# Attention loop of a gated cross-attention block: three banks for scores, two for shifted products, and the maxima's two parts on GpSimd

## The diff under test

Scores get banks 0 to 2 and shifted products banks 3 and 4. TensorE's step becomes: three scores with the last two shifted products of group i - 3, the transposes, then the fourth score with the first two shifted products of group i - 2, then values. ScalarE's order follows. Both parts of the maxima move from VectorE to GpSimd, whose other work in the loop is cut to one piece per step. The work between batches (attention transposed, projection) goes through the bank of the transposes instead of the bank of queries and outputs. Fillers (small matmuls whose results are not used) stand in the first three steps and ahead of the loop; those in the last steps are gone. After the loop the last normalisation comes ahead of the second layer norm's scaling.

```diff
-WARM_UP, WARM_START = 7, 2
+WARM_UP, WARM_START, WARM_FILL = 7, 8, 6
-    RING, AHEAD = 4, 2
+    RING, AHEAD = 5, 2
-        S_BANK, ST_BANK, O_BANK, T_BANK, T2_BANK = banks[0:2], banks[2:5], banks[5], banks[6], banks[7]
-        C_AT, C_PJ = T2_BANK, [[T2_BANK, T2_BANK] for b in range(B - 1)] + [[T2_BANK, T_BANK]]
+        S_BANK, ST_BANK, O_BANK, T_BANK, T2_BANK = banks[0:3], banks[3:5], banks[5], banks[6], banks[7]
+        C_AT = [T_BANK] * (B - 1) + [T2_BANK]
+        C_PJ = [[T_BANK, T_BANK] for b in range(B - 1)] + [[T2_BANK, T_BANK]]
...
+            def maxima(g):
+
+                b, n = g // NG, g % NG
+                dst = Qx[:, TB * b:TB * b + TB, GH * n:GH * n + GH, :]
+                pool.wait_ge(s_max, 4 * g + 4)
+                pool.tensor_copy(dst[:, :, :, R_MAX], nmax[g % 2][:, :, :]).then_inc(mhi_ok, 1)
+                pool.wait_ge(mhi_ok, g + 1)
+                pool.tensor_tensor(dst[:, :, :, R_MAX + 1], nmax[g % 2][:, :, :], dst[:, :, :, R_MAX],
+                                   ALU.subtract).then_inc(m_ok, 1)
...
-            for n in range(NT):
-                residual_with_bias(n)
-            for t in range(SHT):
-                shared_weights(t)
+            for g in range(GROUPS):
+                maxima(g)
+                if g < NT:
+                    residual_with_bias(g)
+                t, part = (g - NT) // 3, (g - NT) % 3
+                if 0 <= t < SHT and part == 0:
+                    shared_high(t)
+                if 0 <= t < SHT and part == 1:
+                    shared_low_first(t)
+                if 0 <= t < SHT and part == 2:
+                    shared_low_second(t)
...
             def step(i):
-                g = i - 2
-                if 0 <= g < GROUPS:
-                    for n in range(3):
-                        exponentials(g, n)
+                g, late = i - 2, i - 3
+                busy = i in ATTN_STEPS or i in PROJ_STEPS
+                if i - 1 in ATTN_STEPS:
+                    transposed_attention(ATTN_STEPS.index(i - 1))
+                if 0 <= late < GROUPS:
+                    exponentials(late, 2)
+                    exponentials(late, 3)
                 if 0 <= i - 1 < GROUPS:
                     queries_with_max(i - 1)
+                if busy and i + AHEAD < GROUPS:
+                    evacuate_t(i + AHEAD)
                 if 0 <= g < GROUPS:
-                    exponentials(g, 3)
-                if i + AHEAD < GROUPS:
+                    exponentials(g, 0)
+                    exponentials(g, 1)
+                if not busy and i + AHEAD < GROUPS:
                     evacuate_t(i + AHEAD)
...
-            def maxima(g):
-
-                b, n = g // NG, g % NG
-                dst = Qx[:, TB * b:TB * b + TB, GH * n:GH * n + GH, :]
-                dve.wait_ge(s_max, 4 * g + 4)
-                dve.tensor_tensor(dst[:, :, :, R_MAX], nmax[g % 2][:, :, :],
-                                  consts[:, 0, 0:TB * GH].rearrange("p (t h) -> p t h", t=TB), ALU.add).then_inc(mhi_ok, 1)
-                dve.wait_ge(mhi_ok, g + 1)
-                dve.tensor_tensor(dst[:, :, :, R_MAX + 1], nmax[g % 2][:, :, :], dst[:, :, :, R_MAX],
-                                  ALU.subtract).then_inc(m_ok, 1)
...
-                if i == GROUPS + 2:
+                if i == GROUPS + 1:
                     variances(0, NT - TB)
-                    inverse_deviations(0, NT - TB)
-
-
+
+
+            normalise(PAIRS - 1)
+            inverse_deviations(0, NT - TB)
             for b in range(B - 1):
                 normalise_rows(b, xn2[:, b], xn2_ok)
-            normalise(PAIRS - 1)
...
-                    if qt == 0 and 4 * i + n >= 2:
-                        pe.wait_ge(s_max, 4 * i + n - 1)
+                    if qt == 0 and 4 * i + n >= SB:
+                        pe.wait_ge(s_max, 4 * i + n - SB + 1)
...
-                    if kt == 0 and 4 * i + n >= 3:
-                        pe.wait_ge(exp_ok, 4 * i + n - 2)
+                    if kt == 0 and 4 * i + n >= STB:
+                        pe.wait_ge(exp_ok, 4 * i + n - STB + 1)
...
-                if new and shifted:
-                    pairs(score(i, 0), shifted_score(i - 2, 0))
-                    pairs(score(i, 1), shifted_score(i - 2, 1), shifted_score(i - 2, 2))
+                if new and weighted:
+                    pairs(score(i, 0), shifted_score(i - 3, 2))
+                    pairs(score(i, 1), shifted_score(i - 3, 3))
+                    pairs(score(i, 2))
...
                 if new and shifted:
-                    pairs(score(i, 2), shifted_score(i - 2, 3))
-                    pairs(score(i, 3))
+                    pairs(score(i, 3), shifted_score(i - 2, 0))
+                    pairs(shifted_score(i - 2, 1))
...
                 if weighted:
                     values(i - 3)
+                else:
+                    keep_warm(WARM_FILL, O_BANK)
...
-                if i > GROUPS:
-                    keep_warm(3, S_BANK[0])
...
             attention_transposed(B - 1)
-            keep_warm(4, S_BANK[0])
+            keep_warm(2, S_BANK[0])
```

More of the change, by code:

```diff
@@ L230, in gated_cross_attention_moe @@
         PROJ_STEPS = {NG * (b + 1) + 6 + 2 * t: (b, t) for b in range(B - 1) for t in range(TB)}
-        SCORE_HEADS = [(n + GH // 2) % GH for n in range(GH)]
+        SB, STB = len(S_BANK), len(ST_BANK)
         xf = x.rearrange("b (t p) d -> p (b t) d", p=P)
@@ L370, in residual_with_bias, with shared_high @@
                 pool.tensor_tensor(x_sb[:, n, :], x_sb[:, n, :], bout_sb[:, :], ALU.add).then_inc(xb_ok, 1)
-            def shared_weights(t):
+            def maxima(g):
[6 more added lines that the diff above has]
+                                   ALU.subtract).then_inc(m_ok, 1)
+            def shared_high(t):
                 if t == 0:
@@ L376, in shared_weights, with shared_low_first, shared_low_second @@
                 rows = P if t < SFULL else SREST
[L377 to L380, removed]
-                pool.wait_ge(ws_hi, 2 * t + 2)
-                pool.tensor_tensor(w1l[t][:, :, 0:rows], src1, w1h[t][:, :, 0:rows], ALU.subtract).then_inc(ws_ok, 1)
-                pool.tensor_tensor(w2l[t][0:rows, :], src2, w2h[t][0:rows, :], ALU.subtract).then_inc(ws_ok, 1)
-            for n in range(NT):
-                residual_with_bias(n)
-            for t in range(SHT):
-                shared_weights(t)
+                pool.tensor_copy(w1h[t][:, :, 0:rows], w1s[:, :, P * t:P * t + rows]).then_inc(ws_hi, 1)
+                pool.tensor_copy(w2h[t][0:rows, :], w2s[0:rows, t, :]).then_inc(ws_hi, 1)
+            def shared_low_first(t):
+                rows = P if t < SFULL else SREST
+                pool.wait_ge(ws_hi, 2 * t + 1)
+                pool.tensor_tensor(w1l[t][:, :, 0:rows], w1s[:, :, P * t:P * t + rows], w1h[t][:, :, 0:rows],
+                                   ALU.subtract).then_inc(ws_ok, 1)
+            def shared_low_second(t):
+                rows = P if t < SFULL else SREST
+                pool.wait_ge(ws_hi, 2 * t + 2)
+                pool.tensor_tensor(w2l[t][0:rows, :], w2s[0:rows, t, :], w2h[t][0:rows, :], ALU.subtract).then_inc(ws_ok, 1)
+            for g in range(GROUPS):
[9 more added lines that the diff above has]
+                    shared_low_second(t)
             def shared_low_part(u):
@@ L509, in exponentials @@
                 act.activation(probs[g % 2][:, :, n, :],
-                               ST_BANK[(4 * g + n) % 3][:, :].rearrange("p (t q) -> p t q", t=TB),
+                               ST_BANK[n % STB][:, :].rearrange("p (t q) -> p t q", t=TB),
                                ACT.Exp, scale=SCALE).then_inc(exp_ok, 1)
@@ L531, in step @@
                     act.activation(oT[p % 2][:, :], O_BANK[:, 0:N], ACT.Copy).then_inc(o_ok, 1)
-                if i in ATTN_STEPS:
-                    transposed_attention(ATTN_STEPS.index(i))
             def transposed_attention(b):
@@ L538, in transposed_attention @@
                     act.wait_ge(pj_mm, TB * (b - 1))
-                act.activation(attnT[b % 2], C_AT.rearrange("p (t k q) -> p t k q", t=TB, k=KD), ACT.Copy).then_inc(aT_ok, 1)
+                act.activation(attnT[b % 2], C_AT[b].rearrange("p (t k q) -> p t k q", t=TB, k=KD), ACT.Copy).then_inc(aT_ok, 1)
             for i in range(GROUPS + 3):
@@ L765, in row_max @@
                 dve.wait_ge(s_mm, 4 * i + n + 1)
-                dve.tensor_reduce(nmax[i % 2][:, :, SCORE_HEADS[n]],
-                                  S_BANK[n % 2][:, :].rearrange("p (t k) -> p t k", t=TB),
+                dve.tensor_reduce(nmax[i % 2][:, :, n],
+                                  S_BANK[(4 * i + n) % SB][:, :].rearrange("p (t k) -> p t k", t=TB),
                                   AX.X, ALU.max, negate=True).then_inc(s_max, 1)
@@ L816, in _ @@
                     row_max(i, 3)
-                    maxima(i)
                 if i - 1 in PROJ_STEPS:
@@ L992, in transposes @@
                     pe.wait_ge(t_ok, i)
```

(49 more changed lines are left out.)

## The computation

```python
x = x + tanh(g_xattn) * attention(layernorm(x), ctx)   # rotary positions on q and k
#   logits = einsum('bqhd,bkhd->bhqk', q, k) * scale ; w = softmax(logits)
#   attn = einsum('bhqk,bkhd->bqhd', w, v) ; attn @ Wout + bout
x = x + tanh(g_ffn) * moe(layernorm(x))
#   shared: mean of relu(x @ w1 + b1) @ w2 + b2 ; routed: sum of gates * (the same), top 6 of 32
```

## Where the time went without the edit

| what | value |
|---|---|
| time, median of 3 runs | 456.51 us (455.06 to 468.48) |
| time of the profiled execution | 453.48 us |
| its span in the profile | 451.5 us |
| TensorE matmul busy | 426.4 us (94%) |
| VectorE busy | 279.4 us (62%) |
| ScalarE busy | 192.3 us (43%) |
| GpSimd busy | 141.9 us (31%) |
| row maxima on VectorE (L766), 128 of them | 82.3 us busy, 12.1 us idle before them |
| exponentials on ScalarE (L509), 128 of them | 70.3 us busy, 26.7 us idle before them |
| first and last row maximum start at | 31.9 us, 157.9 us |

### Its profile

How to read it: one execution, slowest core, us unless ns; L and a number is a source line. 1 busy time by engine, 2 the same in 40 slices (tenths; PEclk the granted TensorE clock), 3 DMA queues, 4 the chain that set the end, 5 groups by cost and what they waited for, 6 DMA issues and landing times.

```text
span 451.5 us, 8155 instructions
## 1 busy us (share of the span) xinstructions
PE 426.4 (94%) x2617; PEld 322.5 (71%) x2617; DVE 279.4 (62%) x589; ACT 192.3 (43%) x371; POOL 141.9 (31%) x231
## 2 busy tenths in 40 slices
PE   7778999999999987999999999999999999999996
PEld 5556665665656556776888888888888888888884
DVE  7988788679789734635455555555555444455454
ACT  4784788668777742622222222222222222222221
POOL 8369100000000010532444444333333344444430
PEclk9995899699999998999999999999999999999999
DMA  7200000000000007939995323333333343333102
GB/s 217 79 1 1 1 1 2 1 0 4 0 2 1 1 1 196 316 86 272 338 250 139 93 93 93 93 94 93 95 98 102 102 107 93 99 93 93 46 0 93
DMA packets 27960, 39.41 MB, mean 87 GB/s; under 512 B 3634, under 2 KB 22114, under 8 KB 27938
## 3 DMA queue, kind: packets, MB, share of 16 engines
q1 hardware_dynamic: 26897, 39.11, 30.8%
q10 hardware_dynamic: 1040, 0.01, 0.1%
HBM read 37.93 MB, written 1.18 MB: 87 GB/s over the span
## 4 chain that ended last, share of the span: by engine, by line
PE 83%; DVE 10%; issue 2%; ACT 2%; DMA 1%; SPq 0%; DVEq 0%
PE psum L1195 28%; PE psum L1212 28%; PE psum L1015 7%; PE psum L1064 7%; DVE nmax L766 5%; PE psum L1115 2%; PE psum L1049 2%; PE psum L996 2%; PE psum L1077 1%; PE psum L921 1%; DMA x_sb<-in_x_dram 1%; DVE attn L781 1%; PE psum L961 1%; PE psum L1250 1%; PE psum L1029 1%
## 5 line engine op out<-in xcount | busy, mean ns | idle before, releaser
L612 ACT ACTIVATE hh<-hu 128x512 fp32r<-128x512 f32 x88 | 55.6, 633 | 186.6 <-DVE hu L890 186.6
L890 DVE SCALAR_TENSOR_TENSOR hu<-psum,b1cols,G 128x512 f32<-128x512 f32 x88 | 65.8, 750 | 109.6 <-PE psum L1195 99.2
L766 DVE TENSOR_REDUCE nmax<-psum 128x2 f32<-128x512 f32 x128 | 82.3, 686 | 12.1 <-PE psum L1015 10.6
L509 ACT ACTIVATE probs<-psum 128x512 f32<-128x512 f32 x128 | 70.3, 605 | 26.7 <-PE psum L1029 26.3
L1212 PE MATMUL psum<-hh,w2h 128*128 128x512 f32 (+1 forms) x188 | 73.3, 390 | 0.0
L1212 PE MATMUL psum<-hh,w2l 128*128 128x512 f32 (+1 forms) x188 | 73.2, 389 | 0.0
L1212 PE MATMUL psum<-hl,w2h 128*128 128x512 f32 (+1 forms) x188 | 73.1, 389 | 0.0
L896 DVE SCALAR_TENSOR_TENSOR hl<-hu,hh 128x512 fp32r<-128x512 f32 x88 | 61.1, 697 | 9.1 <-ACT hh L612 9.1
L428 POOL CAST w2h<-w 128x256 fp32r x44 | 18.4, 419 | 129.9 <-PE psum L1212 129.9
L1195 PE MATMUL psum<-xTh,w1h 128*128 128x512 f32 (+1 forms) x188 | 58.2, 391 | 0.0
L1195 PE MATMUL psum<-xTl,w1h 128*128 128x512 f32 (+1 forms) x188 | 58.0, 389 | 0.0
(11 more groups left out here) (146 smaller groups left out, 519.7 us busy)
## 6 DMA issues: line engine op xcount, KB each, us to landing
G<-gates_by_expert SPq DMA_DIRECT2D x40, 256.0 KB, 3.9
w<-in_L_ffn_rw_dram SPq DMA_DIRECT2D x4, 1408.0 KB, 11.4
w<-in_L_ffn_rw_dram SPq DMA_DIRECT2D x2, 2816.0 KB, 18.2
G<-gates_by_expert SPq DMA_DIRECT2D x8, 448.0 KB, 3.6
G<-gates_by_expert SPq DMA_DIRECT2D x8, 384.0 KB, 3.5
G<-gates_by_expert SPq DMA_DIRECT2D x8, 320.0 KB, 3.5
G<-gates_by_expert SPq DMA_DIRECT2D x8, 192.0 KB, 3.7
x_sb<-in_x_dram SPq DMA_DIRECT2D x4, 256.0 KB, 4.5
```

The costliest lines, as they stand in the source:

```text
L509: act.activation(probs[g % 2][:, :, n, :], ST_BANK[(4 * g + n) % 3][:, :].rearrange("p (t q) -> p t q", t=TB), ACT.Exp, scale=SCALE).then_ ...
L612: act.activation(hh[(SHT + j) % 2][:, cols], hu[2 * j + half][:, :], ACT.Relu).then_inc(rhh_ok, 1)
L766: dve.tensor_reduce(nmax[i % 2][:, :, SCORE_HEADS[n]], S_BANK[n % 2][:, :].rearrange("p (t k) -> p t k", t=TB), AX.X, ALU.max, negate=True ...
L890: dve.scalar_tensor_tensor(out=hu[2 * (j % 2) + half][:, :], in0=H_BANK[2 * (j % 2) + half], scalar=b1cols[:, bass.ds(it * len(G) + j, 1)] ...
```

## Measured

Run time went down by 3.1%.

The changed kernel takes 441.37 us (median of 4 runs, 439.38 to 443.0) against 455.78 us (median of 4 runs, 454.83 to 468.48): 14.4 us less, a ratio of 0.9688 with a 95% interval of 0.963 to 0.9747. It is faster by 3.1%. The span of its profiled execution is 440.0 us, 11.5 us less than the 451.5 us of before. The long runs of the kernel before go with a low clock (468.48 us is one of them); the comparisons leave them out.

What follows compares the result with a forecast made beforehand. The prediction held that no engine is bound alone in the loop, VectorE and TensorE waiting in turn, with TensorE's work capping the gain. Loop 6, start 1.5 and tail 1.5 us make 9 off 455.5: 446.5 us, range 438 to 455.

Steps and rivals of the forecast that it cites:

- Relief of VectorE: Attention loop: both parts of the maxima go to idle GpSimd, taking 0.35 us a step off VectorE.
- the rival case: Loop: GpSimd's maxima over 1 us late, TensorE waits; 0.3 us more a step, about 464 us; chance of over 2% slower 0.09.
- The loop's term: Attention loop: a third bank lets a maximum run during transposes and values; about 0.2 us a step, some 6 us.
- The cap: Attention loop: TensorE's own work, 18.69 of 20 us, limits the gain to about 0.2 us of 3.62 us a step.
- The clock's term: Start of the loop, clock 0.50 from 38 to 42 us: fillers may bring full clock sooner, about 1.5 us.
- The tail's term: End of the loop: turned order removes most of TensorE's 2.52 us idle before the transposes of attn; about 1.5 us.

## Review

### Why the prediction was right, and where its terms were off

The prediction was 446.5 us with a range of 438 to 455 and even odds on more than 2%; the measured 441.37 us lies in the range and the direction is right. Its sum came to 9 us of gain; the measured gain is 14.4 us. Point by point:

**The main cause.** TensorE's order and the PSUM banks fit each other in the changed kernel, so that it hardly stands for either reader. Before, a score waited about 0.25 us in nearly every step for VectorE to read one of two banks (28 waits, 7.1 us from 50 us on); after, 3 such waits, 0.9 us. At full clock a step is 0.28 us shorter, 8.6 us over 31 steps. The changed kernel with two score banks again took 513.34 us, and the kernel before with the new banks in its old order 509.9 us, against 441.37 us for the changed kernel. Much of that excess is a lower clock, but the step is longer without it: at a granted clock of 1.00 the 22nd step took 4.37 us with two score banks, 3.88 us in the kernel before and 3.67 us in the changed one, and the 24th step 4.87 us with the new banks in the old order, 3.93 us before and 3.67 us in the changed kernel. The change also put the work between batches through another bank, which was not tried alone; steps without that work gained 0.2 us each, steps with it 0.31 us, so a part of the gain can be its.

**Relief of VectorE.** The prediction named the 0.35 us a step that VectorE loses to GpSimd as part of the gain. That step failed. With the two parts of the maxima put back on VectorE the changed kernel took 441.75 us, and moving them to GpSimd in the kernel before left two steps at 7.25 us. VectorE had the room: in the kernel before it was busy 17.44 of 20 us. GpSimd starts the first part 0.07 us after the last row maximum and has both done 0.55 us after it, which the distance in TensorE's order hides, as the prediction said; the rival case, about 464 us through late maxima, did not come: TensorE waited 0.5 us in all for them. (Its price, 0.3 us a step, makes 9.6 us over 32 steps, and 455.5 and 9.6 are 465.1 us, not 464.)

By the Trainium skill (Perfetto Trace Analysis, section GPSIMD Engine Instruction) a GpSimd span in a profile is unreliable and one should go by the spacing of starts. Here the two parts last 0.20 and 0.21 us by their spans and start 0.27 us apart (68.52 and 68.79). As the second waits for the first's result, this spacing can't tell a span that is too short from a wait, so no run here shows it; nothing above depends on it.

**The loop's term.** Predicted 0.2 us a step, 6 us; measured 0.28 us a step, 8.6 us at full clock. The mechanism, a third bank that lets a row maximum run under other work of TensorE, was right. The cap was not: the prediction held that TensorE's own work leaves only its idle time to gain, 1.31 of 20 us before, which is 0.24 us a step of 3.62. In steps without work between batches the gain, 0.2 us, stayed below it, but over the last 14 steps it was 0.28 us, although TensorE's matmuls stood only 1.85 us in the kernel before from 100 to 140 us, 0.18 us a step, and 1.64 us in the changed one. The idle time of the matmuls is less than what a step loses to a wait, as a stretch of the kernel before shows (start us, us, engine, line, operation; PEld is the weight load of a score, L1015 a score):

```profile
67.19 0.27 PE L1029 MATMUL psum<-QT,QK 32*128 32x256 f32 x1
67.56 0.29 PEld L1015 LDWEIGHTS psum<-QK 32*128 32x128 f32 x2 [0.30 <-DVE nmax L766]
67.56 0.50 PE L1015 MATMUL psum<-QK 32*128 32x256 f32 x2
```

The weight load of the last score stood 0.30 us for a row maximum, but between the matmuls only 0.10 us is idle (67.46 to 67.56), as the span of the matmul ahead covers the rest. The waits of the weight loads, 0.25 us a step before and 0.03 us now, come nearer to what a step gained.

**The clock's term.** Predicted 1.5 us for fillers at the start; without them the changed kernel took 445.8 us, 4.4 us more. The size was off by a factor of about three, because at 0.50 the steps grow by half and the stretch is long: without the fillers, with the clock at 0.50 until past 58 us, four steps took 19.6 us (40.99 to 60.61) where the changed kernel took 12.9 (42.51 to 55.42). In the kernel before the fillers alone brought 0.7%, 454.05 us, and there not at the start, where the first four steps took 16.9 us with them and 16.6 us without, but near 80 us. The prediction named only the stretch at 0.50 at the start; the kernel before has a second one from 80 to about 87 us, where it takes about 2.4 us more for two steps than with the fillers. The changed kernel has it neither with its fillers nor without them.

The Trainium skill (TensorE: Matmul & The Clock Gate, section What's actually happening) says that the clock gate is throttled by default and that activity releases it. At the start of the loop the trace agrees: 2.35 of 4 us busy went with a fall to 0.50, 2.96 of 4 us busy with 1.00. In the kernel before with the maxima on GpSimd it differs: the clock stayed at 0.50 from 60 to 80 us with TensorE busy 20.00 of 20 us by the profile, and there the measurement decides.

**The tail's term.** Predicted 1.5 us from putting the last normalisation first. From the first row maximum of the last step to the first matmul of the experts it is 26.30 us in the kernel before (156.02 to 182.32) and 23.49 us (143.26 to 166.75) in the changed kernel with the maxima on VectorE, whose clock held: 2.8 us. The wait of 2.52 us ahead of the transposes of attn is gone, 0.18 us in this timeline (columns as above):

```profile
156.61 0.39 ACT L551 ACTIVATE oT<-psum 128x256 f32<-128x256 f32 x1 [1.19 <-PE psum L1081]
...
158.34 0.63 PE L1120 MATMUL psum<-ident,attn 128*128 128x128 f32 x4 [0.18 <-PE psum L939]
```

In the profiled execution of the changed kernel all of it was given back. The same part of its timeline:

```profile
156.71 1.94 PE L1079 MATMUL psum<-probs,Vx 128*32 128x256 f32 x16 [1.17 <-ACT probs L533]
158.71 0.38 ACT L561 ACTIVATE oT<-psum 128x256 f32<-128x256 f32 x1 [2.06 <-PE psum L1079]
...
161.18 1.12 PE L1118 MATMUL psum<-ident,attn 128*128 128x128 f32 x4
```

The values take 1.94 us at a granted clock of 0.50 (1.07 at full clock), and the stretch is 26.89 us (143.19 to 170.08). The change took the fillers out of the last steps; whether this causes that fall wasn't tried, and the kernel with the maxima on VectorE has no fillers there either and kept its clock. The mean clock of this execution was 0.987, that of the changed kernel's three others 0.993 to 0.996.

So the time lies in the range although all three terms were too small: the step by 2.6 us, the fillers by 2.9 us, the tail by up to 1.3 us. The separate measurements don't add up to the microsecond, as the clock differs from run to run.

### What to carry to other kernels

Where one engine fills PSUM banks for two readers, read for each bank which wait stands ahead of its next fill, and choose the split of banks and the order of work together: here the kernels with only one of the two were 11 to 12% slower than the kernel before, and the one with both 3.1% faster. Read the waits of the weight loads beside the idle time of the matmuls, which was the smaller of the two here. Work moved off an engine that still had room in the step brought nothing, whatever its busy share. In a loop whose granted clock falls at times, a wait of about 1 us a step cost about twice its length (72 us more, where 31 waits of 1.1 us are 34 us), and a few fillers where the pipeline starts are cheap against it.

### What the runs showed of the hardware that was not expected

- The granted clock fell again and again in a loop in which TensorE never stood longer than 1.2 us for a semaphore: with two score banks 0.70 from 120 to 140 us and 0.50 from 180 to 200 us, at 16.48 and 17.48 of 20 us busy. In the kernel before, with waits of 0.25 us a step (18.69 of 20 us busy), it stayed mostly at 1.00. The Trainium skill (TensorE: Matmul & The Clock Gate, section A second HAM failure mode: psum-queue depth-cycling) tells of a kernel whose TensorE idles for short times between groups as it goes through PSUM banks and whose clock oscillates; this trace agrees.
- A loop at half clock can go on so though little in it waits: with the maxima on GpSimd alone the clock was 0.50 from 60 to 80 us while TensorE was busy 20.00 of 20 us by the profile.
- In the kernel before a small VectorE operation twice took 0.65 us instead of 0.17, both times while GpSimd ran an addition of 128x256 elements that had started about 0.1 us ahead of it. Not every GpSimd operation did that: at 34.81 us it took 0.17 us beside the end of a TENSOR_SCALAR. The row maxima, which read PSUM, took 675 to 696 ns throughout. The timeline of before:

```profile
35.02 0.17 DVE L793 TENSOR_TENSOR Qx<-nmax,Qx 128x8 fp32r<-128x8 f32 x1
35.12 5.52 POOL L370 TENSOR_TENSOR x_sb<-x_sb,bout_sb 128x256 f32<-128x256 f32 x8
...
38.64 0.65 DVE L790 TENSOR_TENSOR Qx<-nmax,consts 128x8 fp32r<-128x8 f32 x1
...
39.32 0.65 DVE L793 TENSOR_TENSOR Qx<-nmax,Qx 128x8 fp32r<-128x8 f32 x1
```
